# Attention projections as three float32r products, their split weights brought in per group through a ring of two

## The diff under test

Six weights of 512x512 (cross-attention queries and output; values, gate, query-and-key, output of the gated attention) and the small first decay weight are split into a high and a low float32r part in the first group; the six are stored in DRAM. From the second group on each is loaded again, 2 MB at a time, into one of two slots, once the last use of what the slot held is done. The activations are split when they are turned: ScalarE writes the high part, VectorE the low one. Each product becomes three. The MLP's first splits move to later steps, and the multiplication by the norm's weight moves from GpSimd into the split.

```diff
+AW = ["wq_x", "wo_x", "wv", "wg", "wqk", "wo_g"]
+FOLDED = {"wg", "wqk"}
-SPLIT_AT = {"b_gate": ["su0", "su1"], "b_keys": ["sd0", "sd1"]}
+SPLIT_FIRST = {"next_norm": ["aw0"], "next_values": ["aw1"]}
+SPLIT_AT = {"a_values1": ["aw2"], "b_gate": ["aw3"], "b_silu": ["aw4"], "b_keys": ["aw5"],
+            "b_scores0": ["su0", "su1"], "b_read0": ["sd0", "sd1"]}
-        weights = ab("weights", [P, XW_N + GW_N])
+        aring = ab("aring", [P, 2, 2, KD, D], f32r)
+        def a_slot(n):
+            return (n + 1) % 2
+        def wait_weight(eng, n, g):
+            if first(g):
+                eng.wait_ge(aw_lo, n + 1)
+            else:
+                eng.wait_ge(aw_loaded[a_slot(n)], (g * 3 - 3 + n // 2 + 1) * 16)
...
# SyncE
+            def store_weight(n):
+                eng.wait_ge(aw_lo, n + 1)
+                eng.dma_start(aw_split[n], aring[:, a_slot(n), :, :, :]...).then_inc(aw_stored[a_slot(n)], 16)
+                if n + 2 < len(AW):
+                    load_araw(n + 2)
+            def load_weight(n, last_use, g, stored=None):
+                wait_full(eng, last_use, g)
+                if stored is not None:
+                    eng.wait_ge(aw_stored[a_slot(n)], stored * 16)
+                eng.dma_start(aring[:, a_slot(n), :, :, :]..., aw_split[n]).then_inc(aw_loaded[a_slot(n)], 16)
...
+                elif name == "next_queries1" and not first(g):
+                    load_weight(AW.index("wv"), "q1", g)
+                elif name == "a_out" and not first(g):
+                    load_weight(AW.index("wg"), "w1", g)
+                elif name == "b_values" and not first(g):
+                    load_weight(AW.index("wqk"), "gv1", g)
+                elif name == "b_silu" and not first(g):
+                    load_weight(AW.index("wo_g"), "gg1", g)
+                elif name == "b_keys" and not last_group(g):
+                    load_weight(AW.index("wq_x"), "gk", g, stored=3 if first(g) else None)
+                elif name == "b_out" and not last_group(g):
+                    load_weight(AW.index("wo_x"), "wo1", g, stored=3 if first(g) else None)
...
# ScalarE: the high part; VectorE: the low part and the bank's release
+            def turn_hi(name, dst, t, g, done):
+                wait_full(eng, name, g)
+                eng.activation(dst[:, :, t * P:(t + 1) * P], bank(name)[:, :]..., ACT.Copy).then_inc(done, 1)
+            def turn_lo(name, hi, lo, t, g, done):
+                eng.wait_ge(done, g * TILES + t + 1)
+                cols = slice(t * P, (t + 1) * P)
+                freed(eng.tensor_tensor(lo[:, :, cols], bank(name)[:, :]..., hi[:, :, cols].bitcast(f32), ALU.subtract), name)
...
# VectorE, the output's tile: scaled in place, then split
-                    freed(eng.tensor_tensor(o_t[:, :, t * P:(t + 1) * P], o_sb[:, t, :]..., bank(f"rb{t}")..., ALU.mult), f"rb{t}")
+                    freed(eng.tensor_tensor(o_sb[:, t, :], o_sb[:, t, :], bank(f"rb{t}")[:, :], ALU.mult), f"rb{t}")
+                    wait_evacuated(eng, f"rb{t}", g)
+                    eng.sem_inc(out_scaled, 1)
+                    eng.wait_ge(out_hi_set, g * TILES + t + 1)
+                    eng.tensor_tensor(o_lo[:, :, cols], o_sb[:, t, :]..., o_hi[:, :, cols].bitcast(f32), ALU.subtract).then_inc(out_split, 1)
...
# TensorE
-            def rows(name, src_t, t, w, g):
+            def rows(name, hi, lo, t, n, g):
+                wait_weight(eng, n, g)
                 wait_bank_free(eng, name, g)
                 for k in range(KD):
-                    last = eng.matmul(bank(name)[:, :], src_t[:, k, t * P:(t + 1) * P], w[:, k, :], ...)
+                    last = three_passes(eng, bank(name)[:, :], hi[:, k, cols], lo[:, k, cols],
+                                        aring[:, a_slot(n), 0, k, :], aring[:, a_slot(n), 1, k, :], k == 0, k == KD - 1)
-            def columns(name, w, src_t, first, g):
+            def columns(name, n, block, g):
+                wait_weight(eng, n, g)
...
+                        last = three_passes(eng, bank(name)[:, m * GT:(m + 1) * GT], aring[:, a_slot(n), 0, k, cols],
+                                            aring[:, a_slot(n), 1, k, cols], normed_hi[:, k, :], normed_lo[:, k, :], ...)
```

More of the change, by code:

```diff
@@ L97, with last_group @@
 V_N, V_AB, V_C, A_AB = 4, 28, 67, 3
-SPLIT_AT = {"b_gate": ["su0", "su1"], "b_keys": ["sd0", "sd1"]}
+SPLIT_FIRST = {"next_norm": ["aw0"], "next_values": ["aw1"]}
+SPLIT_AT = {"a_values1": ["aw2"], "b_gate": ["aw3"], "b_silu": ["aw4"], "b_keys": ["aw5"],
+            "b_scores0": ["su0", "su1"], "b_read0": ["sd0", "sd1"]}
 def first(g):
     return isinstance(g, int) and g == 0
+def last_group(g):
+    return isinstance(g, int) and g == GROUPS - 1
 class Chain:
@@ L124, in link, with build @@
         self.settle()
-def build(nc, x, ctxt, consts, vecs, xw, gw, kg2, cw, gate_w, ew, out, phases=2):
+def build(nc, x, ctxt, consts, vecs, kvw, kg1, aw, kg2, cw, gate_w, ew, out, phases=2):
     f32, i32, u32 = mybir.dt.float32, mybir.dt.int32, mybir.dt.uint32
@@ L140, in build @@
         z_rows = nc.dram_tensor("z_rows", (ROWS, D), f32, kind="Internal").ap()
+        aw_split = nc.dram_tensor("aw_split", (len(AW), P, 2 * KD * D), f32, kind="Internal").ap()
         cw_split = nc.dram_tensor("cw_split", (J, P, 2 * WJ), f32, kind="Internal").ap()
@@ L160, in build @@
         resid = sb("resid", [P, TILES, D])
+        early = ExitStack()
+        araw = early.enter_context(nc.sbuf_tensor("araw", [P, 2, KD, D], f32))
+        early.close()
         normed2_hi = sb("normed2_hi", [P, KD, GT], f32r)
@@ L207, in ab @@
             return attentions.enter_context(nc.sbuf_tensor(name, shape, dt))
-        weights = ab("weights", [P, XW_N + GW_N])
[L211 to L221, removed]
+        aring = ab("aring", [P, 2, 2, KD, D], f32r)
+        kv_w = ab("kv_w", [P, 2 * D])
+        wk_x, wv_x = kv_w[:, 0:D], kv_w[:, D:2 * D]
+        wkg1 = ab("wkg1", [P, KD, LR])
+        wkg1_hi = ab("wkg1_hi", [P, KD, LR], f32r)
+        wkg1_lo = ab("wkg1_lo", [P, KD, LR], f32r)
         x_in = ab("x_in", [P, TILES, D])
@@ L224, in build @@
         ctx_t = ab("ctx_t", [P, GB, SEQ])
-        normed_t = ab("normed_t", [P, KD, GT])
+        normed_hi = ab("normed_hi", [P, KD, GT], f32r)
+        normed_lo = ab("normed_lo", [P, KD, GT], f32r)
         q_t = ab("q_t", [P, HG, GT])
@@ L230, in build @@
         pair_t = ab("pair_t", [P, TILES, H, P])
-        o_t = ab("o_t", [P, KD, GT])
+        o_hi = ab("o_hi", [P, KD, GT], f32r)
+        o_lo = ab("o_lo", [P, KD, GT], f32r)
+        decay = ab("decay", [P, 2, GC * GT])
         x1 = ab("x1", [P, TILES, D])
@@ L269, in build @@
         banks = [stack.enter_context(nc.psum_tensor(f"bank{n}", [P, 512], f32)) for n in range(8)]
-        consts_in, xw_in, gw_in, small_in = sem("consts_in"), sem("xw_in"), sem("gw_in"), sem("small_in")
+        consts_in, kv_in, small_in = sem("consts_in"), sem("kv_in"), sem("small_in")
+        araw_in, aw_stored, aw_loaded = ([sem(f"{n}{k}") for k in range(2)] for n in ("araw_in", "aw_stored", "aw_loaded"))
+        aw_hi, aw_lo, kg1_hi_set, kg1_lo_set = sem("aw_hi"), sem("aw_lo"), sem("kg1_hi_set"), sem("kg1_lo_set")
+        x_hi_set, o_hi_set, y_hi_set = sem("x_hi_set"), sem("o_hi_set"), sem("y_hi_set")
+        out_scaled, out_hi_set, out_split = sem("out_scaled"), sem("out_hi_set"), sem("out_split")
         ident_set = sem("ident_set")
@@ L340, in wait_loaded, with weight_used @@
                 eng.wait_ge(w_loaded[part][slot_], (g * per + n + 1 - per) * 16)
+        def a_slot(n):
[5 more added lines that the diff above has]
+                eng.wait_ge(aw_loaded[a_slot(n)], (g * 3 - 3 + n // 2 + 1) * 16)
+        def weight_used(eng, n):
+            wait_full(eng, {"wq_x": "q1", "wo_x": "w1", "wv": "gv1", "wg": "gg1", "wqk": "gk", "wo_g": "wo1"}[AW[n]], 0)
         def three_passes(eng, out_, w_hi, w_lo, m_hi, m_lo, start, stop):
@@ L356, in iterate @@
                     step(name, 0)
+                for split_step in SPLIT_FIRST.get(name, []):
+                    step(split_step, 0)
             for name in TIMELINE:
@@ L391, in load_raw, with load_araw @@
                 eng.dma_start(cw_raw[:, j % SLOTS, RAW[part]], cw[j][:, RAW[part]]).then_inc(raw_in[part][j % SLOTS], 16)
+            def load_araw(n):
+                eng.dma_start(araw[:, n % 2, :, :], aw[n]).then_inc(araw_in[n % 2], 16)
+            def store_weight(n):
+                eng.wait_ge(aw_lo, n + 1)
+                eng.dma_start(aw_split[n], aring[:, a_slot(n), :, :, :].rearrange("p m k d -> p (m k d)").bitcast(f32))\
+                   .then_inc(aw_stored[a_slot(n)], 16)
+                if n + 2 < len(AW):
[4 more added lines that the diff above has]
+                    eng.wait_ge(aw_stored[a_slot(n)], stored * 16)
+                eng.dma_start(aring[:, a_slot(n), :, :, :].rearrange("p m k d -> p (m k d)").bitcast(f32), aw_split[n])\
+                   .then_inc(aw_loaded[a_slot(n)], 16)
```

(149 more changed lines are left out.)

7 lines of the change are left out of this document (2 added, 5 removed).

## The computation

```
x = x + cross_attention(layernorm(x), ctx_512)       # x: 64 x 32 x 512
x = x + gated_attention_and_mlp(layernorm(x))
x = x + moe(layernorm(x))                            # 64 experts, top 8
# cross_attention
qp = q @ Wq.T;  k, v = split(latent_kv @ Wkv_expand.T)
out = softmax(mask(q k^T / sqrt(32))) v @ Wout.T     # 16 heads of 32
# gated attention, 16 heads, and its gated MLP of width 1408
xn = rmsnorm(x, ln1_w)
q = xn @ Wq;  k = xn @ Wk * scaling;  v = xn @ Wv;  g = xn @ Wg + bg
gk = log_sigmoid(xn @ Wkg1 @ Wkg2 + bkg2) / 16
S = S * exp(gt) + kt vt;  ot = qt S                  # a scan over 32 tokens
x = x + (silu(g) * norm(o)) @ Wo
xn2 = rmsnorm(x, ln2_w)
x = x + silu(xn2 @ W1) * (xn2 @ W3) @ W2
```

## Where the time went without the edit

| What | Value |
|---|---|
| Time, median of three runs | 1821.95 us (1820.24 to 1825.62) |
| Profiled execution: its time, its span | 1813.86 us, 1811.8 us |
| TensorE matmul busy | 1563.1 us, 86% |
| TensorE weight load busy (overlaps) | 1307.1 us, 72% |
| VectorE busy | 1094.0 us, 60% |
| ScalarE busy | 647.5 us, 36% |
| GpSimd busy | 640.2 us, 35% |
| DMA | 339.61 MB, mean 187 GB/s |
| A VectorE subtraction of 128x512 from PSUM (line 1379) | 686 ns |

### Its profile

How to read it: one execution, slowest core, us unless ns; L and a number is a source line. 1 busy time by engine, 2 the same in 40 slices (tenths; PEclk the granted TensorE clock), 3 DMA queues, 4 the chain that set the end, 5 groups by cost and what they waited for, 6 DMA issues and landing times. The chain is left out here.

```text
span 1811.8 us, 29431 instructions
## 1 busy us (share of the span) xinstructions
PE 1563.1 (86%) x11040; PEld 1307.1 (72%) x11040; DVE 1094.0 (60%) x2341; ACT 647.5 (36%) x1056; POOL 640.2 (35%) x474
## 2 busy tenths in 40 slices
PE   4878988989989989989989782699999999999996
PEld 3456876866767767767767572598888888888885
DVE  4436574574573563663664534487777777777774
ACT  2333432233033133223322101355555555555552
POOL 5010122130130130130231212466666656665664
PEclk8879999999999999999999795799999999999998
DMA  6205544534533623534443382699999999999995
GB/s 244 95 26 183 196 173 159 174 142 143 198 119 108 221 95 130 199 110 146 168 163 113 137 308 95 193 266 258 259 256 264 267 253 264 262 259 260 255 257 83
DMA packets 89125, 339.61 MB, mean 187 GB/s; under 512 B 14208, under 2 KB 15632, under 8 KB 69264
## 3 DMA queue, kind: packets, MB, share of 16 engines
q1 hardware_dynamic: 56208, 270.32, 43.5%
q0 software_dynamic: 32768, 67.26, 16.8%
HBM read 276.98 MB, written 60.56 MB: 186 GB/s over the span
## 5 line engine op out<-in xcount | busy, mean ns | idle before, releaser
L573 POOL DMA_INDIRECT out<-e_y,table x128 | 237.6, 1856 | 218.0 <-issue 174.2
L344 PE MATMUL bank<-e_xt_hi,e_gu_hi 128*128 128x256 f32 x1024 | 295.6, 289 | 1.6 <-DVE e_xt_lo L1379 1.6
L345 PE MATMUL bank<-e_xt_lo,e_gu_hi 128*128 128x256 f32 x1024 | 290.9, 284 | 0.0
L346 PE MATMUL bank<-e_xt_hi,e_gu_lo 128*128 128x256 f32 x1024 | 290.9, 284 | 0.0
L506 POOL TENSOR_TENSOR rstd<-var_e,const 128x2 f32<-128x2 f32 (+1 forms) x40 | 65.7, 1649 | 583.0 <-DVE row_max L1238 370.7
L344 PE MATMUL bank<-normed_hi,cring 128*128 128x256 f32 x704 | 207.7, 295 | 31.2 <-DVE normed_lo L1270 19.4
L345 PE MATMUL bank<-normed_lo,cring 128*128 128x256 f32 x704 | 200.5, 285 | 0.0
L346 PE MATMUL bank<-normed_hi,cring 128*128 128x256 f32 x704 | 200.2, 284 | 0.0
L344 PEld LDWEIGHTS bank<-e_xt_hi,e_gu_hi 128*128 128x128 f32 x1024 | 197.3, 193 | 1.8 <-issue 1.8
L345 PEld LDWEIGHTS bank<-e_xt_lo,e_gu_hi 128*128 128x128 f32 x1024 | 197.6, 193 | 0.0
L346 PEld LDWEIGHTS bank<-e_xt_hi,e_gu_lo 128*128 128x128 f32 x1024 | 197.6, 193 | 0.0
(11 more groups left out here) (188 smaller groups left out, 3063.8 us busy)
## 6 DMA issues: line engine op xcount, KB each, us to landing
cring<-cw_split SPq DMA_DIRECT2D x77, 1024.0 KB, 5.1
e_w<-in_ew SPq DMA_DIRECT2D x64, 1024.0 KB, 5.6
cring<-cw_split SPq DMA_DIRECT2D x77, 512.0 KB, 5.3
e_w<-in_ew SPq DMA_DIRECT2D x64, 512.0 KB, 6.0
cw_split<-cring SPq DMA_DIRECT2D x11, 1024.0 KB, 4.9
cw_raw<-in_cw SPq DMA_DIRECT2D x11, 512.0 KB, 7.0
cw_split<-cring SPq DMA_DIRECT2D x11, 512.0 KB, 3.0
out<-resid SPq DMA_DIRECT2D x9, 512.0 KB, 3.0
```

The costliest lines, as they stand in the source:

```text
L344: eng.matmul(out_, w_hi, m_hi, start=start, stop=False)
L345: eng.matmul(out_, w_hi, m_lo, start=False, stop=False)
L346: return eng.matmul(out_, w_lo, m_hi, start=False, stop=stop)
L573: eng.indirect_dma_start(out, bass.IndirectOffsetOnAxis(ap=table[:, e * HALVES + h, 0:1].bitcast(u32), axis=0), e_y[e % 2][:, h, :], None, ...
```

## Expected

TensorE was taken as the limit in the steady groups, busy 128 of 140 us. 1822 - 64 (products) + 40 (waits and subtractions) + 5 (first group) = 1803, taken as 1798 us for overlapping waits; range 1768 to 1830 us.

## Timing with the edit

The edit cost 3.5% of the run time.

The kernel took 1885.38 us (median of four runs, 1879.77 to 1888.19) against 1822.62 us before (four runs, one more than in the table ahead): ratio 1.0353, 95% interval 1.0322 to 1.0384. The profiled execution took 1879.77 us, its span is 1878.0 us.

What follows compares the result with a forecast made beforehand.

Steps and rivals of the forecast that it cites:

- the hand-over of the low parts: VectorE's subtraction for each turned tile before its product can start: about 1 us a group exposed, or 2.
- The prediction's own way to a loss: Loads through the ring of two make TensorE wait 10 us a group, not 3: about 1850 us; slower had chance 0.18.
- The price of the products: On TensorE, three float32r instructions replace a plain float32 product: about 8 us a group saved, 64 us over eight groups.
- The waits on the reloads: TensorE waiting for query and key weights, and MLP chunks queued behind such loads: estimated 3 us a group.
- the DMA share: Share of time the DMA engines work in the groups: to rise from 0.43 to about 0.8 with 12.6 MB more each.
- The prediction's last step: Over the whole kernel, part of the waits hide behind each other, so 1798 us is taken instead of 1803.
- The first group: Six weights split on ScalarE and VectorE before their first use: estimated 5 us more.

## Review

### Why the prediction was wrong

**The main cause.** The change made the kernel 3.5% slower (1885.38 us against 1822.62) because the 2 MB reloads stand in front of what TensorE needs next. With the reloads cut to 128 KB each the kernel took 1838.33 us, ratio 1.0126; with all bytes moved, but two of the six reloads issued later, it took 1843.84 us, ratio 1.0143. So 2.3 of the 3.5 points hang on the reloads, and most of them on their place in the queue rather than on their volume. With no product waiting for a low part, small reloads still bring 1.8 points (ratio 1.0184 to 1.0000); the hand-over of the low parts, told below, is worth 1.3 to 1.7 in the same way. The prediction's own way to a loss, 10 us a group of waits on the reloads and about 1850 us, came nearer, but has nothing of the other terms below.

**The price of the products: right.** The prediction took 8 us a group off TensorE, from starts 0.24 and 0.12 us apart. Undisturbed and from start to start, two tiles of values (8 products of 512 columns) fell from 7.06 to 5.56 us and the gate, queries and keys (32 of 256) from 13.63 to 11.52 us. That is 0.19 and 0.07 us a product, where 0.17 and 0.08 were forecast, and again about 8 us a group.

**The waits on the reloads: the step that failed.** The prediction gave them 3 us a group and looked for them at the query and key weights. Those were in time: no wait of TensorE names a reload. The chunks of the MLP were late, which the prediction named, and so was the start of the loop, which it did not. In 300 to 1000 us TensorE waited 30.3 us for chunks (5.8 before) and 18.2 us at the loop's first scores (1.5 before): 41.2 us more in about five groups, some 8 us a group. The largest was that for one half chunk (512 KB of the MLP's weights), issued behind two reloads and the next group's inputs, 3.85 to 5.58 us in each of five groups; with one of these reloads moved behind it the kernel took 1854.87 us, ratio 1.0189, and no wait for a chunk was longer than 1.6 us.

SyncE, which issues the loads in the order of its list, is not what made the chunks late by its own waits: the run with reloads of 128 KB kept every issue and every wait of SyncE at its place, and TensorE's waits for chunks came to 4.9 us. The mean load does not show it either: the prediction put the DMA share at about 0.8, where its own figures give 0.43 x 252 / 149 = 0.73, and 0.62 was measured. But the engines are full where the chunk is late: from 489 to 499 us the share was 0.97. The Trainium skill says in "DMA: Bandwidth & Descriptors", section "Queues, rings and completion order", that each DMA engine consumes the descriptors of a ring in ring order. The trace agrees: the half chunk issued at 488.74 us, behind a reload whose issue ends at 487.41, let TensorE go on only at 499.63, 10.9 us later, where half chunks land in 5.9 us in the median.

**The hand-over of the low parts: mis-sized, and in part a different mechanism.** The prediction gave the subtraction that each turned tile needs before its product 1 us a group, or 2. TensorE waited 19.0 + 8.2 + 1.9 = 29.1 us for low parts in about five groups, near 6 us each. A subtraction takes 0.68 us; the rest is its place in VectorE's order. The prediction's last step, that waits hide behind each other, held in part: the MLP's waits for low parts fell from 41.1 to 13.0 us, and h_lo's part of it was back at 28.4 us with small reloads; yet all waits together rose from 62.0 to 115.3 us. In the group's end, after the change:

```profile
534.63 1.28 DVE L1385 TENSOR_TENSOR y<-y,bank 128x512 f32<-128x512 f32 x2
...
539.61 1.29 DVE L1399 TENSOR_TENSOR resid<-x,y 128x512 f32<-128x512 f32 x2 [1.31 <-DMA z_rows<-normed]
541.03 1.29 DVE L1219 TENSOR_TENSOR normed_lo<-bank,normed_hi 128x512 fp32r<-128x512 f32 x2
```

```profile
542.68 0.55 PE L370 MATMUL bank<-normed_hi,aring 128*128 128x256 f32 x1 [2.69 <-DVE normed_lo L1219]
...
543.46 0.41 PE L370 MATMUL bank<-normed_hi,aring 128*128 128x256 f32 x1
543.68 0.41 PE L371 MATMUL bank<-normed_lo,aring 128*128 128x256 f32 x1
```

The query product used to need ScalarE alone, which was free. Now it needs a subtraction that stands behind a whole norm and residual on VectorE, and that chain itself waits 1.31 us for a store in the loaded DMA queue. With no product waiting for a low part the kernel took 1851.51 us, ratio 1.0184.

**A cost that was not reckoned with: VectorE's chain at the group's end.** With small reloads and no waits for low parts the kernel took 1817.27 us, ratio 1.0000: the loss gone, but the groups only 1 us shorter each than before the change. TensorE waited 19.8 us for the choice of experts and 7.5 us for the norm instead, on a VectorE that had the subtractions in its queue. With these left out too it took 1796.36 us, ratio 0.9878, and the groups were 5 us shorter each; the wait for the choice of experts fell from 4.0 to 2.2 us a group, where it had been 0.4 at most. In that stretch VectorE sets the end, and a faster TensorE in part only waits sooner.

**The clock was not reckoned with either.** Over 300 to 1000 us the granted clock fell from 0.99 to 0.93. The rows show where: after the waits of 4.50 and 2.69 us the matmuls start 0.43 us apart (512 columns) or 0.22 us (256) instead of 0.24 and 0.12. The granted clock is 0.50 from 498 to 504 us and from 542 to 548 us, the lower of the two levels of 1.2 and 2.4 GHz. So these waits cost more than their own length. An estimate from the two means: between levels of 1.00 and 0.50, a mean lower by 0.06 is 0.12 of the 700 us, some 16 us a group, more at the lower level. If TensorE had work in all of it, half of that is lost, so at most 8 us a group. With the reloads cut to 128 KB the clock was 0.97, with no product waiting for a low part still 0.93, so most of this comes with the reloads.

**The first group: mis-sized.** The prediction gave its splits 5 us; its second norm comes 14.7 us later. The waits of its start show TensorE 7.4 us at an output's low part, queued behind the centering and splitting of the values' weight, and 4.1 us at a split weight:

```profile
PE bank L370 <- DVE o_lo L1219: 7.4, 1, 7.4
...
PE bank L370 <- DVE aring L1236: 4.1, 1, 4.1
```

With no product waiting for a low part that norm came 9.1 us later than before the change, with reloads of 128 KB as well 6.8 us later, and with these small reloads alone again 14.7 us. So more than a third of the 14.7 us is the hand-over of the low parts. No run took the splits themselves apart, so that they are the rest is only argued.

### What to carry to other kernels

A prefetch that is never waited for can still be the cost: look at what is issued behind it in the same queue, and issue a large load that has time after the small ones that have none. When a hand-over moves from an idle engine to a busy one, price it by what stands ahead of it in that engine's order, not by its own length. And before counting a saving on the busiest engine, look stage by stage at which other chain is next in line: here the shorter products at the group's end met VectorE earlier.

### What the runs showed of the hardware

The wait at the loop's start was not expected. The first scores of a loop pass, in the kernel after the change:

```profile
555.89 1.47 PE L974 MATMUL bank<-k_diag,q_t 128*32 128x128 f32 x42 [0.78 <-issue]
561.29 0.85 PE L974 MATMUL bank<-k_diag,q_t 128*32 128x128 f32 x22 [3.93 <-issue]
```

TensorE stops 3.93 us among matmuls that wait for nothing the profile shows; before the change the longest such stop was 0.7 us. The values' reload is issued at 552.55 us, just ahead. With it put behind the loop's start, on top of the query weight's reload moved behind the half chunk, the stops in 300 to 1000 us fell from 19.1 to 8.4 us, so that reload lengthens them. The DMA rows bear on it too. From 553.9 to 558.9 us only the queue of the reload moves packets, 1.77 MB, and the two queues for instructions none; from 558 to 561 us these move one packet each:

```profile
q8 instruction: 1, 0.02, 2.0%
q14 instruction: 1, 0.01, 1.2%
```

That it is the fetch of the loop's instructions which waits is inferred. The Trainium skill says in "Runtime: NRT & Kernel Launch", section "Instruction fetch mechanics", that a taken branch to a target outside the current window forces a DMA fetch before execution can go on. The traces fit this, as the stop comes at the loop's first instructions and follows the DMA load, but no run here took the branch away.
